# Unread TensorE products in the waits between the second attention and the router, and the second batch's bias and depooled rows moved

### What does this kernel compute?

```python
x = x + _L1_attn_ref(_layernorm(x), Wq, Wk, Wv, ln_gamma, ln_beta)       # softmax attention, its output normalised
# depooling step, of embeds = _layernorm(x)
h = rmsnorm(embeds, g_res)
h = jnp.einsum('bld,ed->ble', h, W_in) + b_in
depool_out = depool[jnp.arange(bsz)[:, None], plug]                      # 77 pooled rows, spread over 512 tokens
x = x + depool_out + h
# mixture of experts, of xt = _layernorm(x) as 1024 tokens
scores = jax.nn.softmax(xt @ wg, axis=-1)                                # the router, 8 experts
top_scores, sel = jax.lax.top_k(scores.T, 512)
routed = xt[sel] * top_scores
routed_out = (silu(routed @ w1) * (routed @ w3)) @ w2
x = x + scatter_add(routed_out)
```

### Which lines change?

Unread products are issued at seven places: two ahead of the last turn of the attention's sums, five and five around the first batch's depooled rows, four ahead of the second batch's input product, three behind it, three and six around the first batch's logits. The second batch's bias goes behind the transposes of the first batch's y, and its depooled rows behind the first batch's input product. All of them run in TensorE's own order; the waits on other engines are the same.

```diff
@@ -731,24 +731,42 @@
                 if n >= 2 and n % 2 == 1:
                     turn_out(n // 2 - 1)
             values(NPAIR - 1)
+            keep_busy(2)
             turn_out(NPAIR - 1)
 
 
             pe.wait_ge(loaded["bin"], 16)
             pe.wait_ge(s["tw_ready"], NPSTEP * NPAIR)
-            for b in range(B):
+            def add_bias(b):
 
                 pe.matmul(bank[2 + b], lhsT=cst("ones", 1), rhs=bin_row, start=True, stop=False)
+
+            def add_depooled(b):
+
                 for t in range(TB * b, TB * b + TB):
                     pe.matmul(bank[2 + b][:, (t % TB) * D:(t % TB + 1) * D], lhsT=onehot[:, b, (t % TB) * P:(t % TB + 1) * P],
                               rhs=depool[:, b, :], start=False, stop=False)
-            for b in range(B):
-                transpose_y(4, (b,))
+
+            def add_input(b):
+
                 pe.wait_ge(yT_ready, YT0[4] + b + 1)
                 for t in range(TB * b, TB * b + TB):
                     last = pe.matmul(bank[2 + b][:, (t % TB) * D:(t % TB + 1) * D], lhsT=yT[:, t * P:(t + 1) * P], rhs=win[:, :],
                                      start=False, stop=(t % TB == TB - 1))
                 last.then_inc(s["e_psum"], 1)
+
+            add_bias(0)
+            keep_busy(5)
+            add_depooled(0)
+            keep_busy(5)
+            transpose_y(4, (0,))
+            add_bias(1)
+            add_input(0)
+            add_depooled(1)
+            transpose_y(4, (1,))
+            keep_busy(4)
+            add_input(1)
+            keep_busy(3)
 
 
             pe.wait_ge(loaded["wqkv1"], 144)
@@ -836,8 +854,10 @@
                 last.then_inc(s["rank_psum"], 1)
 
             transpose_y(5, (0,))
+            keep_busy(3)
             pe.wait_ge(yT_ready, YT0[5] + 1)
             logits(0)
+            keep_busy(6)
             transpose_y(5, (1,))
             pe.wait_ge(experts_in, 48)
             pe.wait_ge(s["x4_ready"], 2)
```

### What does the profiler show before the change?

The page is one execution under the profiler, slowest core; times in us unless marked ns, Lnnn a source line. Parts: engine busy times, 40 slices in busy tenths (PEclk is TensorE's granted clock), DMA queues, the critical chain, the costliest instruction groups (busy, mean ns, idle before and its releaser), DMA issues.

```text
span 393.4 us, 6822 instructions
## 1 busy us (share of the span) xinstructions
PE 341.5 (87%) x2370; PEld 214.5 (55%) x2372; DVE 285.3 (73%) x833; ACT 212.3 (54%) x388; POOL 111.9 (28%) x133
## 2 busy tenths in 40 slices
PE   8969976886155775999999999998889999999996
PEld 3523434664022434666666766675655455556995
DVE  5699788397786766688787898984856646655664
ACT  3868625566361636788787787885144444442000
POOL 5510001322055107354454453550006712100000
PEclk9999999899566697899999999999569999999999
DMA  8200000000000035399100000000000000000001
GB/s 238 98 1 2 0 2 0 0 2 2 0 0 0 1 109 129 118 144 274 37 2 2 1 2 2 2 2 2 1 0 0 0 2 0 0 2 2 1 2 53
DMA packets 11360, 12.12 MB, mean 31 GB/s; under 512 B 1812, under 2 KB 9983, under 8 KB 11135
## 3 DMA queue, kind: packets, MB, share of 16 engines
q1 hardware_dynamic: 10799, 11.37, 11.4%
q10 hardware_dynamic: 528, 0.33, 0.4%
HBM read 9.59 MB, written 2.10 MB: 30 GB/s over the span
## 4 chain that ended last, share of the span: by engine, by line
PE 70%; DVE 18%; ACT 7%; issue 2%; DMA 1%; POOL 1%; DVEq 0%; ACTq 0%
PE psum L696 16%; PE psum L800 12%; PE psum L816 7%; PE psum L711 7%; PE psum L686 5%; PE psum L768 2%; DVE y L1285 2%; PE psum L430 2%; PE psum L393 2%; PE psum L441 2%; PE psum L460 2%; DVE stats L1268 2%; PE psum L785 2%; PE psum L412 1%; PE psum L386 1%
## 5 line engine op out<-in xcount | busy, mean ns | idle before, releaser
L1564 DVE CUSTOM_DVE_ANT_0 ring<-psum,const 128x512 f32<-128x512 f32 x128 | 80.6, 686 | 19.9 <-PE psum L686 19.9
L1091 ACT ACTIVATE big<-psum 128x512 f32<-128x512 f32 x128 | 69.4, 599 | 15.9 <-PE psum L696 14.0
L1228 POOL TENSOR_SCALAR ring<-ring,tmax 128x512 f32<-128x512 f32 x80 | 55.1, 693 | 57.8 <-DVE tmax L1564 57.7
L696 PE MATMUL psum<-const,ring 128*128 128x128 f32 x512 | 68.1, 284 | 0.0
L696 PEld LDWEIGHTS psum<-const,ring 128*128 128x128 f32 x512 | 56.8, 144 | 14.8 <-issue 7.6
L800 PE MATMUL psum<-big,arena 128*128 128x512 f32 x112 | 50.9, 594 | 0.1
L888 ACT ACTIVATE big<-psum 128x512 f32<-128x512 f32 (+3 forms) x34 | 21.7, 642 | 22.7 <-PE psum L544 8.4
L1144 ACT ACTIVATE sg<-psum 128x512 f32<-128x512 f32 x28 | 16.7, 597 | 31.3 <-PE psum L800 31.2
L711 PE MATMUL psum<-big,vpad 128*32 128x256 f32 x512 | 30.9, 382 | 0.5 <-ACT big L1091 0.5
L800 PEld LDWEIGHTS psum<-big,arena 128*128 128x128 f32 x112 | 19.9, 190 | 20.2 <-issue 20.2
L1185 POOL TENSOR_TENSOR big<-big,nmx 128x616 f32<-128x616 f32 x8 | 9.7, 1214 | 62.0 <-DVE nmx L1425 62.0
(11 more groups left out here) (265 smaller groups left out, 583.8 us busy)
## 6 DMA issues: line engine op xcount, KB each, us to landing
arena<-in_w SPq DMA_DIRECT2D x2, 1024.0 KB, 12.3
qk_parts<-arena SPq DMA_DIRECT2D x12, 128.0 KB, 2.1
big<-qk_parts SPq DMA_DIRECT2D x8, 128.0 KB
big<-qk_parts SPq DMA_DIRECT2D x8, 96.0 KB
x<-in_x SPq DMA_DIRECT2D x2, 256.0 KB, 3.8
big<-qk_parts SPq DMA_DIRECT2D x8, 64.0 KB
out_x<-x SPq DMA_DIRECT2D x2, 256.0 KB, 2.3
const<-in_const SPq DMA_DIRECT2D x1, 486.5 KB
```

The costliest lines, as they stand in the source:

```text
L696: last = pe.transpose(bank[4 + i % 3][:, k * P:(k + 1) * P], tw[:, i % 8, k * P:(k + 1) * P], ident)
L1091: act.activation(pT[:, pair % 2, i % 2, :, (j // 2) * P:(j // 2 + 1) * P], bank[4 + i % 3].rearrange("p (k n) -> p k n", k=4), ACT.Exp, sc ...
L1228: pool.tensor_scalar(tw[:, i % 8, :], tw[:, i % 8, :], -1.0, tmax[:, i % 8:i % 8 + 1], ALU.mult, ALU.add).then_inc(s["shifted_pool"], 1)
L1564: dve.tensor_tensor_reduce(out=tw[:, i % 8, :], in0=bank[i % 4], in1=cst("dist")[:, at:at + S], scale=1.0, scalar=-3.0e38, op0=ALU.mult, o ...
```

### How long did it take before?

| what | value |
|---|---|
| median of 3 runs | 394.08 us (391.49 to 397.65) |
| the profiled execution's own time | 395.23 us |
| its span | 393.4 us |
| mean granted TensorE clock | 0.925 |
| TensorE (PE) busy | 341.5 us (87%) |
| VectorE (DVE) busy | 285.3 us (73%) |
| ScalarE (ACT) busy | 212.3 us (54%) |
| GpSimd (POOL) busy | 111.9 us (28%) |
| chain that ended last | PE 70%, DVE 18%, ACT 7% |

### What was expected?

VectorE, with short ScalarE hops, bounds the chain to the router's rows, then TensorE alone at half clock for 7.7 us. A 3.5 us saving in two cases of three, close to 2.7 on average off 394.1; predicted 391.2 us, range 388.3 to 395.3.

### Did it help?

Change in run time: -0.6%.

In 20 executions each the changed kernel took 392.31 us (390.24 to 394.15) and the kernel before 395.10 us (391.42 to 400.16). The ratio is 0.994, 95% interval 0.9918 to 0.9961: 0.4 to 0.8% faster. The profiled execution of the changed kernel took 394.15 us, with a span of 392.3 us and a mean granted clock of 0.924; it is the slowest of the 20, whose mean granted clocks average 0.941, so the two traces are compared by stretches and not by spans.

The account below looks back on a forecast made before the run.

Parts of the forecast that it names:

- 7.7 us fall to about 4.2: From 289.44 to 297.13 us, TensorE's four 512-column products and logits reach full clock, taking 3.5 us off the end.
- the groups fit into the waits: Unread products, about 0.24 us each at full clock, in groups of two to six, fit waits of 0.5 to 2.8 us.
- two cases of three: How often TensorE was counted on to get full clock and save 3.5 us; on average close to 2.7 us.
- the slower case: Clock falls despite filling; moved depooled rows and unread products delay second batch's transposes and input product about 2 us: 396 us.
- full clock from 271 to 289 us: Condition for the gain: TensorE dense enough there to be granted full speed, so the 7.7 us behind it shrink.
- half clock between 271 and 289 us: Attention's end to router's rows: VectorE sets the chain, so TensorE at 0.50 clock costs next to nothing.
- fit with nothing to spare: Moved bias and depooled rows fit between the first batch's transposes and the second's if the clock is full.

### Why was the prediction right?

The forecast was 391.2 us, 2.9 below the 394.1 it started from; measured were 392.31 us against 395.10, 2.8 less. By the interval of the ratio (0.9918 to 0.9961) the gain is 1.5 to 3.2 us.

**The main cause.** The kernel gained because TensorE's work between the last batch's transposes and the spreading of the router's scores, four products of 512 columns with the logits between, no longer meets the half clock. That work took 7.69 us in the first trace of the kernel before, nearly all of it at 1.2 GHz (granted clock 0.50), and 4.42 us at 2.4 GHz (1.00) in the trace after, and the end of the kernel follows it one for one: 96.41 to 96.51 us lie behind it in every trace. Nine unread products around the first batch's logits, alone in the old kernel, brought the time from 395.49 to 392.47 us, ratio 0.9915 (0.9893 to 0.9937): all of the gain. All six of its executions were faster than all 21 of the kernel before.

**The size of the gain.** Said was that 7.7 us fall to about 4.2, 3.5 off the end. They fell to 4.42. The last transposes also came later: the six products in front of them ran to 291.16 us, while the y row they needed was ready at about 290.2. The forecast had the groups fit into the waits; this one did not. From the start of the last value products to the first long product it was 20.22 us for 19.97 before. The whole stretch lost 27.67 - 24.64 = 3.03 us; the spans differ by 1.1 us only, because this execution had started the stretch 1.92 us later (271.22 us for 269.30).

**The chance of it.** Said was 3.5 us in two cases of three, 2.7 us on average, and the forecast took off 2.9. Two thirds of 3.5 are 2.3, and the slower case lowers that further, so the match with the 2.8 us measured is partly luck. The picture was too simple as well. The forecast made the gain depend on full clock from 271 to 289 us, and that was not needed: in the trace after, the clock was at half from 281.3 to 284.7 us, and with the nine late products alone from 273.3 to 286.9, and the long products ran at full clock both times. The kernel before does not always pay: in a second trace its clock rose at 289.7 us, and three of the four long products ran at full speed (2.82 us for the three against 4.95), which leaves only about 1 us to gain. That was its fastest execution; its median span, 393.7 us, less the 96.45 us behind the stretch and 269.0 us, the mean start of it in eight traces, gives an estimate of 28.2 us for a typical one, near the first trace (27.67) and not the second (25.55). In all three traces with the nine products around the logits, the four long products ran at full clock. The changed kernel's 20 times span 3.9 us, those of the kernel before, taken beside them, 8.7 us.

The Trainium skill's page "TensorE: Matmul & The Clock Gate" says, in the section "Part 1: The HAM clock gate", that where the clock rises is not tied to the kernel's start, and that one kernel shows a different number of slow products from run to run. The traces agree: of the kernel before one had all four long products slow and the other had one. Its clock also fell in different places: with the same code the clock fell at 276.0 us in one and at about 272.6 in another, that is 6.7 and 5.0 us behind the start of the last value products.

**The VectorE chain does not care.** Said was that half clock between 271 and 289 us costs next to nothing, because each add comes directly behind VectorE's own rows. With the old order the second batch's add came 16.06 to 16.29 us behind the start of the last value products, with 6 to 11 of these microseconds at half clock. With the whole change less its nine late products, the clock was full all the way and the add came at 16.06. The most that half clock cost in the old order was 0.24 us.

**The move has no room.** Said was that the moved bias and depooled rows fit with nothing to spare if the clock is full. Two traces bear that out: with the nine late products left out, the clock was full there and the second batch's transposes came 0.40 us behind the start of its y rows, as before the change. In the trace after the clock fell at 281.3 us, the depooled rows took 1.71 us, and the second batch's transposes started 1.8 us behind its first row; only the input product at full clock (1.15 us for 2.08) brought the add back in time. Without the unread products the add was 1.3 to 1.5 us late. That is the delay of about 2 us that the forecast gave as the way to a slower kernel, for which it said 396 us. With the order alone the kernel took 396.01 us, but the match is chance: it is 0.5 us above its own 395.49, ratio 1.0015 (0.999 to 1.0039), and not clear of noise. The move is no part of the gain: unread products in the old order gave 392.47 us.

**What was not seen.** The two groups of products do nearly the same thing twice. Without the nine late ones the kernel still took only 393.30 us (ratio 0.993, 0.9905 to 0.9955), and the low stretch then lasted 3.4 us in both of its traces, where the first trace of the kernel before has 6.8 us (289.7 to 296.5), and one long product of four was slow. An expectation that the gain would vanish without the nine was wrong. How the earlier work shortens a later low stretch is not settled; neither is where in the timed executions of the kernel before, whose clock was lower than in both traces, the rest of the low time lies.

### What carries over to other kernels?

Look for the stretch in which TensorE alone is the chain, and see at which clock it runs: only there does the clock buy time, and the unread products belong directly ahead of it, in waits that are longer than they are. Where VectorE sets the pace, half clock cost 0.24 us at most here in the old order, and filling it is worth little. That holds only as long as TensorE has room: with more work moved ahead of a product that VectorE waits for, half clock cost 1.3 to 1.5 us. Two traces of one kernel can differ by 2 us in the same stretch through the clock alone, so take more than one, and measure stretches from a shared event.

### What was not expected of the hardware?

The granted clock fell while the records show TensorE busy. In the kernel before it fell at 276.0 us, behind almost four microseconds (272.1 to 276.0 us) at 1.00 busy with 1-row bias products and 77-row depooled products; in the changed kernel it fell at about 281.3 us, behind transposes, the 1-row bias and the first of the input product, busy 1.00 from 279 us on. With the bias in its old place and all unread products but one group of five it also fell, at about 276.8 us, behind 1-row and 77-row products of both batches. But it need not fall there: in both traces of the change without the nine late products, TensorE did the same work in the same order up to the router's first transposes, the late 1-row bias included, and the clock stayed at 1.00 until 287.1 and 288.6 us. So what lets it fall is open; that the 1-row products do was not tried.
